# Rows sorted in SBUF by one-hot matmuls in place of indirect DMAs, with smaller expert blocks and the routing and the convolution issued between them

### What is the reference?

```python
x = x + 0.5 * ffn(layernorm(x))        # W1, b1, W2, b2, Wg, bg
x = x + s4d(layernorm(x))
x = x + 0.5 * ffn(layernorm(x))

def ffn(x):                            # 8 experts, hidden 512, top 2
    gate_scores = softmax(einsum('btc,ce->bte', x, Wg) + bg)
    h = relu(einsum('btc,ech->bteh', x, W1) + b1)
    expert_out = einsum('bteh,ehc->btec', h, W2) + b2
    topk_scores, topk_idx = top_k(gate_scores, 2)
    top_probs = softmax(topk_scores)
    return sum(take_along_axis(expert_out, topk_idx[..., None], 2) * top_probs[..., None], 2)

def s4d(x):                            # 64 states, length 256, 128 channels
    kernel = einsum('dn,dnk->dk', C * B_bar, exp(log_A_bar * k))
    return causal_convolution(x, kernel) + D * x
```

### What does the change do?

- The DRAM table, its fills, its indirect scatters, its loads and the transposes go. For a unit of 256 tokens VectorE builds one-hot matrices of 512 columns, TensorE multiplies x by them, which gives the unit's rows transposed and sorted by expert, ScalarE copies them out, and VectorE copies eight segments of 256 columns, one for each expert, to the places of the experts' rows in SBUF (`xs`).
- Expert blocks have 128 rows; a stage has 39 of them. A block's outputs take one indirect DMA. The row numbers are made by a matmul of one-hot matrices that GpSimd builds.
- The layer norm's output sums to zero over channels, so the last channel's weights are subtracted from the others and that channel carries b1. The gate is multiplied in the same way, from bf16 and fp16 parts. b2 is added by one matmul.
- The loops are unrolled. A list of places says after which block each piece of other work is issued on each engine: the first convolution and layer 2's first routing stand in stage 2, the second ones in stage 3. A piece whose place is behind the last block is issued after the loop.
- The convolution has 4 matmuls for each channel in place of 6, in 8 blocks of 16 channels, and its Toeplitz matrices are loaded for each group in a ring of three. The sums of its kernel are made on GpSimd.

The core of the diff; only added and kept lines are shown after the first hunk:

```diff
-BR = 2 * P
-ROUND = 4
-NB = (TG * P * TOP_K - E) // BR + E
-ROW = 2 * D + 2
-SPARE = NB * BR
-ROUNDS = -(-NB // ROUND)
-STATES_PER_BLOCK = N_STATE // ((ROUNDS - 2) * ROUND)
...
+UNITS = TG // 2
+PAIRS = 2 * P * TOP_K
+NSB = (TG * P * TOP_K - E) // P + E
+SEG = 2 * P
+XCOLS = NSB * P + E * SEG
+WE = 4 * HID + D
...
+class Side:
+    def __init__(self, pieces):
+        self.pieces = pieces
+        self.at = next(pieces, None)
+    def upto(self, block):
+        while self.at is not None and self.at <= block:
+            self.at = next(self.pieces, None)
+    def rest(self):
+        self.upto(10 ** 6)
...
+LAG = 2.5
+def router_places(start, step, sort_step):
+    at = {"stat": start, "stat_step": step, "xn": start + 4 * step + 0.2, "xn_step": step}
+    at["logit"], at["logit_step"] = at["xn"] + 1.5, step
+    at["route"] = at["logit"] + UNITS * step + LAG
+    at["exp"] = at["route"] + 0.5
+    at["prefix"] = at["exp"] + 4
+    at["choice"] = at["prefix"] + 0.5
+    at["sort"], at["sort_step"] = at["prefix"] + LAG + 4, sort_step
+    at["rows"], at["rows_step"] = at["sort"] + 1, sort_step
+    return at
+def conv_places(comb, comb_step, step, conv_step):
+    at = {"comb": comb, "comb_step": comb_step, "cxn": comb + UNITS * comb_step + 0.2}
+    at["rev"], at["rev_step"] = at["cxn"] + 1, step
+    at["conv"], at["conv_step"] = at["rev"] + UNITS * step + 0.5, conv_step
+    return at
+AT1 = {**router_places(0, 0.5, 1.25), "powers": 2, "powers_step": 2, "kernel": 14}
+AT2 = conv_places(4, 0.7, 0.5, 1.2)
+AT2 = {**AT2, **router_places(AT2["conv"] + CBLOCKS * AT2["conv_step"] + LAG, 0.5, 1)}
+AT4 = {"comb": 4, "comb_step": 2}
...
+            load_outputs(0, range(UNITS))
+            for c in range(TRING, CBLOCKS + TRING):
+                load_toeplitz(c)
+            load_outputs(1, range(UNITS))
+            for c in range(CBLOCKS + TRING, 2 * CBLOCKS):
+                load_toeplitz(c)
+            load_outputs(2, range(UNITS))
+            for u in range(UNITS):
+                store_out(0, u)
+            load_outputs(3, range(YG))
+            for u in range(UNITS):
...
+                        pool.wait_ge(s_pos, q + 1)
+                    if n >= IDR:
+                        pool.wait_ge(s_idm, n - IDR + 1)
+                    PL.tensor_scalar(idlo[:, n % IDR, :], iota16[:, 0:P], lof[:, q % 2, k, t:t + 1], None, ALU.is_equal)
+                    PL.tensor_scalar(idv[:, n % IDR, :], iota16[:, 0:NSB], hif[:, q % 2, k, t:t + 1], val[:, k, t:t + 1],
+                                     ALU.is_equal, ALU.mult).then_inc(s_idv, 1)
+            def scatter_outputs(n):
+                q, j = divmod(n, NSB)
+                if j == 0:
+                    pool.wait_ge(s_ids, q + 1)
+                pool.wait_ge(s_ya, n + 1)
+                pool.indirect_dma_start(
+                    out=pair_y[q], out_offset=bass.IndirectOffsetOnAxis(ap=rowid[:, q % 2, j:j + 1].bitcast(U32), axis=0),
+                    in_=ysb[:, n % YS, :], in_offset=None).then_inc(s_yst[n % YS], 16)
+            def experts(q, side=None):
+                for j in range(NSB):
+                    if side:
+                        side.upto(j)
+                    scatter_outputs(q * NSB + j)
+                if side:
+                    side.rest()
...
+            w1_less_last_channel()
+            largest_weight()
+            kernel_sums(range(0, 2))
+            slot_values(0, range(TOP_K * TG))
+            kernel_sums(range(2, 4))
+            experts(0, Side(merged(finish_kernel(), ids_side(1, AT1))))
+            experts(1, Side(ids_side(2, AT2)))
+            experts(2, Side(ids_side(3, AT2)))
+            experts(3)
...
+            def weights_high(hi, st, scale, e):
+                A.activation(hi[:, e:e + 2, :], st.rearrange("p (e h) -> p e h", e=E)[:, e:e + 2, :], ACT.Copy,
+                             scale=scale).then_inc(s_wh, 1)
+            def relu(n):
+                act.wait_ge(s_h, n + 1)
+                if n >= HRING:
+                    act.wait_ge(s_y, n - HRING + 1)
+                A.activation(hh[:, n % HRING, :], HB[n % HRING][:, :], ACT.Relu).then_inc(s_relu, 1)
+            def output(n):
+                act.wait_ge(s_y, n + 1)
+                if n >= YS:
+                    act.wait_ge(s_yst[n % YS], 16 * (n // YS))
+                A.activation(ysb[:, n % YS, :], YB[n % YRING][:, 0:D], ACT.Copy).then_inc(s_ya, 1)
+            def experts(q, side=None):
+                base = q * NSB
+                for j in range(NSB):
+                    relu(base + j)
+                    if j >= 2:
+                        output(base + j - 2)
+                    if side:
+                        side.upto(j)
+                output(base + NSB - 2)
+                output(base + NSB - 1)
+                if side:
+                    side.rest()
...
+            def last_powers():
+                for i in range(4, KCHUNKS):
+                    yield AT1["powers"] + (i - 4) * AT1["powers_step"]
+                    kernel_powers([i])
+            experts(0, Side(merged(last_powers(), router_side(1, AT1))))
+            experts(1, Side(merged(conv_side(0, AT2), router_side(2, AT2))))
+            experts(2, Side(merged(conv_side(1, AT2), router_side(3, AT2))))
+            experts(3)
...
+            def onehots(q, u):
+                n = q * UNITS + u
+                if n >= 2:
+                    dve.wait_ge(s_srt, 2 * n - 2)
+                for h in range(2):
+                    ins = V.tensor_scalar(onehot[:, u % 2, h, :], iota16[:, :], rk[:, 0, 2 * u + h:2 * u + h + 1], None, ALU.is_equal)
+                link(ins)
+                for h in range(2):
+                    ins = V.scalar_tensor_tensor(onehot[:, u % 2, h, :], iota16[:, :], rk[:, 1, 2 * u + h:2 * u + h + 1],
+                                                 onehot[:, u % 2, h, :], ALU.is_equal, ALU.add)
+                ins.then_inc(s_ohu, 1)
+            def place_segments(q, u):
+                n = q * UNITS + u
+                if u == 0:
+                    dve.wait_ge(s_tab, q + 1)
+                    dve.wait_ge(s_xsz[q % 2], 1)
+                    if q >= 2:
+                        dve.wait_ge(s_h, NSB * (q - 1))
+                dve.load(regs, utab[0:1, q % 2, u, :, :].rearrange("p a e -> p (a e)"))
+                dve.wait_ge(s_stg, 2 * n + 2)
+                if n:
+                    dve.wait_ge(s_seg, n)
+                rows = xs[q % 2][0:CH, :, :].rearrange("p n s -> p (n s)").bitcast(I32)
+                src = stage[0:CH, u % 2, :, :].rearrange("p n s -> p (n s)").bitcast(I32)
+                for e in range(E):
+                    a = dve.snap(regs[e], min_val=0, max_val=PAIRS)
+                    b = dve.snap(regs[E + e], min_val=0, max_val=XCOLS - SEG)
+                    ins = V.tensor_scalar(rows[:, bass.ds(b, SEG)], src[:, bass.ds(a, SEG)], 0, None, ALU.bitwise_or)
+                ins.then_inc(s_seg, 1)
...
+            def experts(q, side=None):
+                for j in range(NSB):
+                    expert_hidden(q * NSB + j)
+                    if side:
+                        side.upto(j)
+                if side:
+                    side.rest()
+            def combine(q, u):
+                g, n = q % G, q * UNITS + u
+                dve.wait_ge(s_yg[n % YG], 32 * (n // YG + 1))
+                for k in range(TOP_K):
+                    for h in range(2):
+                        t = 2 * u + h
+                        tile = xa[:, g * TG + t, :]
+                        ins = V.scalar_tensor_tensor(tile, yg[:, n % YG, k, h, :], prob[:, q, k, t:t + 1], tile, ALU.mult, ALU.add)
+                    if k == 0:
+                        link(ins)
+                ins.then_inc(s_comb, 1)
+            def conv_output(m, b):
+                n = m * CBLOCKS + b
+                bk = MB[b % 3][:, :].rearrange("p (c s t) -> p c s t", c=CB, s=2)
+                half = cvt[:, (b % 2) * CB:(b % 2 + 1) * CB, :]
+                dve.wait_ge(s_cv, n + 1)
+                link(V.tensor_copy(half, bk[:, :, 0, :]))
+                ins = V.tensor_tensor(half, half, bk[:, :, 1, :], ALU.add)
+                ins.then_inc(s_cve, 1)
+                if b % 2:
+                    dve.wait_ge(s_cve, n + 1)
+                    c0 = (b - 1) * CB
+                    scale = kinv[:, c0:c0 + 2 * CB].rearrange("p (c a) -> p c a", a=1).to_broadcast([P, 2 * CB, TG])
+                    link(V.tensor_tensor(cvt[:, :, :], cvt[:, :, :], scale, ALU.mult))
+                    dst = xa[:, tiles_of(m), c0:c0 + 2 * CB]
+                    link(V.tensor_tensor(dst, dst, cvt[:, :, :].rearrange("p c t -> p t c"), ALU.add))
+            def choices_side(q, at):
+                norm = ROUTER_NORM[q]
+                if q >= G:
+                    for b in range(CBLOCKS):
+                        yield at["conv"] + (b + 1) * at["conv_step"] + LAG
+                        conv_output(q - G, b)
```

(180 more changed lines are left out.)

1405 lines of the change are left out of this document (586 added, 819 removed).

### What does the profiler show before the change?

The page is one execution under the profiler, slowest core; times in us unless marked ns, Lnnn a source line. Parts: engine busy times, 40 slices in busy tenths (PEclk is TensorE's granted clock), DMA queues, the critical chain, the costliest instruction groups (busy, mean ns, idle before and its releaser), DMA issues.

```text
span 605.5 us, 16175 instructions
## 1 busy us (share of the span) xinstructions
PE 425.9 (70%) x4974; PEld 356.9 (59%) x4975; DVE 405.3 (67%) x1230; ACT 277.9 (46%) x611; POOL 340.4 (56%) x396
## 2 busy tenths in 40 slices
PE   0512221999788988898885993308999879999950
PEld 0501221888666777777682992306888657888840
DVE  8788583599776678999499668703554444766636
ACT  1502440699774555554324603204655535566620
POOL 3006487677777686655100007775777776888650
PEclk9999999999989999999655555557999998999995
DMA  7996012232232799961450401113232323433417
GB/s 216 366 440 246 27 44 83 80 89 83 79 87 80 224 374 329 320 216 45 123 178 2 141 4 44 53 50 89 87 96 78 87 79 89 120 118 111 150 48 208
DMA packets 76338, 81.47 MB, mean 135 GB/s; under 512 B 9128, under 2 KB 67712, under 8 KB 75776
## 3 DMA queue, kind: packets, MB, share of 16 engines
q1 hardware_dynamic: 64048, 55.98, 30.1%
q0 software_dynamic: 11520, 24.73, 11.5%
q10 hardware_dynamic: 720, 0.11, 0.1%
HBM read 45.83 MB, written 34.96 MB: 133 GB/s over the span
## 4 chain that ended last, share of the span: by engine, by line
POOL 32%; issue 28%; PE 17%; DVE 15%; DMA 6%; SPq 1%; ACT 1%; POOLq 0%; DVEq 0%; ACTq 0%
POOL slot_x L465 19%; PE bank L1039 16%; POOL pair_y L476 12%; DVE hsplit L866 2%; DMA xs<-slot_x 2%; DVE xa L906 2%; DMA slot_x<-xrow,slots 2%; DMA pair_y<-ysb,rowid 1%; PE bank L1091 1%; DMA xs<-pair_y 1%; DVE st L690 1%; DVE ysb L873 1%; DVE toep L981 1%; DVE xm L950 1%; PE bank L1060 1%
## 5 line engine op out<-in xcount | busy, mean ns | idle before, releaser
L476 POOL DMA_INDIRECT pair_y<-ysb,rowid x184 | 178.4, 970 | 84.1 <-issue 49.2
L866 DVE SCALAR_TENSOR_TENSOR hsplit<-bank,hsplit 128x512 f16<-128x512 f32 x184 | 122.6, 688 | 64.5 <-ACT hsplit L579 61.3
L1039 PE MATMUL bank<-xt,w1p 128*128 128x256 f16 x1104 | 153.8, 277 | 0.0
L1039 PE MATMUL bank<-w2p,hsplit 128*128 x1472 | 138.7, 248 | 19.2 <-DVE hsplit L866 17.5
L465 POOL DMA_INDIRECT slot_x<-xrow,slots x128 | 128.0, 1000 | 40.2 <-issue 34.4
L1039 PEld LDWEIGHTS bank<-w2p,hsplit 128*128 128x128 f16 x1472 | 115.8, 99 | 35.4 <-issue 26.1
L1039 PEld LDWEIGHTS bank<-xt,w1p 128*128 x1104 | 109.4, 99 | 31.2 <-issue 1.9
L579 ACT ACTIVATE hsplit<-bank 128x512 f16<-128x512 f32 x184 | 107.8, 597 | 39.1 <-PE bank L1039 37.3
L588 ACT ACTIVATE ysb<-bank 128x256 f32<-128x256 f32 x92 | 35.4, 384 | 97.8 <-PE bank L1039 79.3
L572 ACT ACTIVATE xt<-bank 128x512 f16<-128x512 f16 x92 | 54.4, 595 | 41.8 <-PE bank L1091 41.1
L1039 PE MATMUL bank<-sel,b1rows 128*128 x184 | 71.5, 388 | 1.3 <-ACT xt L572 1.3
(11 more groups left out here) (152 smaller groups left out, 445.1 us busy)
## 6 DMA issues: line engine op xcount, KB each, us to landing
toep<-kern_d SPq DMA_DIRECT2D x16, 896.0 KB
slot_x<-toep SPq DMA_DIRECT2D x4, 2967.0 KB, 20.9
xs<-slot_x SPq DMA_DIRECT2D x92, 129.0 KB
yg<-pair_y POOLq DMA_DIRECT2D x32, 128.0 KB
toep<-kern_d SPq DMA_DIRECT2D x2, 2048.0 KB, 8.6
pair_y<-ysb,rowid POOLq DMA_INDIRECT x184, 2.2
xa<-in_L_attn_x_dram SPq DMA_DIRECT2D x4, 512.0 KB, 7.2
toep<-in_L_ffn_W_dram SPq DMA_DIRECT2D x1, 2048.0 KB, 13.2
```

The source lines that it names most:

```text
L476: pool.indirect_dma_start(out=pair_y[layer][g], out_offset=bass.IndirectOffsetOnAxis(ap=row, axis=0), in_=ysb[:, n % YS_RING, a, :], in_of ...
L866: V.scalar_tensor_tensor(hl[:, v % 2, half], HB[2 * (v % 2) + j][:, :], 0.0, hh[:, v % 2, half], ALU.max, ALU.subtract).then_inc(s_hl, 1)
L1039: return nc.tensor.matmul(o, lhsT=a, rhs=b, start=start, stop=stop)
```

### What were the times without the change?

| | before |
|---|---|
| time of the profiled execution | 607.45 us |
| span of its profile | 605.5 us |
| PE busy (matmuls) | 425.9 us, 70%, 4974 instructions |
| DVE busy | 405.3 us, 67% |
| ACT busy | 277.9 us, 46% |
| POOL busy | 340.4 us, 56% |
| mean granted TensorE clock | 0.876 of full |
| DMA packets | 76338, 81.47 MB |

### What was expected?

Before the change, GpSimd's table scatters, TensorE's blocks and the between-layer convolution at the lower clock were taken to limit in turn. After it: start 105 + stages 100 + 140 + 140 + 60 + tail 20 = 565 us, range 515 to 625.

### Faster or slower?

New time over old: 1.502, so slower.

The changed kernel takes 910.9 us (median of 4 runs, 910.29 to 911.27) against 606.4 us for the kernel before in the same session (605.43 to 607.79). The ratio is 1.502, with a 95% interval of 1.4985 to 1.505: 305 us slower, where 565 us had been forecast.

The account below looks back on a forecast made before the run.

Parts of the forecast that it names:

- The pace of a block: Expert blocks on TensorE: 1.5 us for 128 rows, estimated from 3.40 us for 256; a pure stage 39 x 1.5 = 60 us.
- Ahead of the first block: Start of stage 1: one group's sort on VectorE replaces the table scatters, so it still begins at about 105 us.
- The sort on VectorE: Stages 2 and 3: about 40 us of sorting each, behind the last block; some 50 us leave TensorE nearly idle.
- Stages 1 to 3: Stage 1, without convolution, 100 us; stages 2 and 3, held by VectorE's work, with waits about 140 us each.
- Waits of fixed orders for one another: Strongest slower case, stages 1 to 3: TensorE, VectorE, ScalarE waits add 25 us each, 640 us; chance of slower 0.19.
- The tail: End of the kernel after the last stage: with two output buffers some 20 us.

### Why was the prediction wrong?

**The main cause.** Of the causes that were isolated this is the largest: the expert matmuls take their addresses from registers, and with 128-column matmuls the register work between them, not the matmuls, sets TensorE's pace. With the expert of each block fixed when the kernel is built, so that addresses are constants and no register is loaded, the kernel took 809.8 us in place of 910.9, and the stage without side work 57 us in place of 115. With the register instructions kept and only the loads of registers dropped it took 884.9 us. So of the 101 us some 26 are the loads, which stop TensorE for up to 6.3 us, and some 75 the working out of addresses between the matmuls. Two more causes were isolated: the table of row numbers, built by GpSimd and TensorE (850.5 us without it, 60 less), and GpSimd's long sums for the convolution's kernel, which hold VectorE back (883.8 us with short ones, 27 less). The three together brought the kernel to 694.0 us, 217 of the 305 us by which it is slower than before.

**The pace of a block, the largest miss with a known cause.** The prediction halved 3.40 us for 256 rows and put a 128-row block at 1.5 us, 60 us for 39. That assumed that a matmul's cost follows its columns. A block took about 2.6 us, and with the loads of registers 39 of them 115 us; the same 39 blocks stand in each of the four stages. The columns themselves were as cheap as assumed: with fixed experts the 39 blocks ran in 57 us. What wasn't priced is that a block of half the columns has as many addresses to work out: 18 register instructions a block before, 19 after, at 0.11 to 0.12 us from weight load to weight load where one stands between. In the kernel before, matmuls of 256 columns, 108 ns apart, covered them.

**The loads of registers.** Not in the sum at all. The kernel before loads 4 registers at a time, about 1.0 us; the changed one 26, up to 6.3 us. In the stage without side work they are 14.5 of the 115 us. Splitting them into 156 loads of 2 registers made 937.7 us of 910.9.

**The table of row numbers.** The matmul of one-hots that makes each output row's number is not in the sum either, though the diff shows it: 256 instructions on GpSimd with a mean of 0.7 us, 182 us, and 128 matmuls that each wait for two of them. 40 us of it stood alone on the chain behind the blocks of the second stage, and ahead of the first block TensorE's own order put the whole table before the first expert matmul. Part of it hid other work, which is why taking it out gave 60 us and not all of that.

**Ahead of the first block.** 105 us were forecast for the start of the first stage and 147 measured. Without the table it was 136 us, with short sums on GpSimd 140, and with both (and fixed experts) 114. That the sort on VectorE would replace the scatters at no cost in time was near the mark; the table and the sums were left out.

**The sort on VectorE.** Its sizes were right: the 64 segment copies of a stage took 0.31 us each and kept it busy for some 15 us where 27 or less had been said, and the one-hots for 17 us where 15 had been said. So was their place, behind the last block of stages 2 and 3, with TensorE at a clock of 0.53: 56 and 57 us where some 50 had been forecast. That this number came near is in part luck. What ended these stretches was GpSimd's table, which the forecast didn't have; without it they were 45 and 44 us, and then VectorE, busy for 39 of them, did set them. Cutting the second choice's one-hots from 512 to 8 columns and the segment copies from 256 to 8, on top of the other three edits, brought the kernel from 694.0 to 678.0 us only, as ScalarE's copies and VectorE's loads of registers stay.

**Stages 1 to 3.** The forecast 100, 140 and 140 us became 175, 231 and 215. Waits of fixed orders for one another were named as the way to be slower, at 25 us a stage; 75 to 91 us a stage came. With the three edits together the stages took 120, 189 and 185 us, so of the 241 us over the forecast some 127 are the causes above and 114 stay, 20 to 49 us a stage. VectorE's work was summed rightly, about 122 us for stage 2 where 120 were measured; that 140 us would do for it with the waits was not.

**The tail.** 20 us forecast, 24 measured.

**What stays open.** With the three edits the kernel is still 88 us slower than before. Its trace shows two stretches of 42 and 41 us with TensorE at a clock of 0.55 to 0.57, and between them, from 422 to 563 us, 141 us in which the blocks share the in-order engines with the convolution and the norms. In the run with fixed experts alone, the chain of the second stage (300 to 470 us) was made of these, by line; behind the matmuls and the Toeplitz loads none is above 6%:

```profile
by line: PE bank L1086 27.9%; DMA toep<-kern_d 15.3%; DVE hl L873 5.6%; ACT xn L528 5.4%; issue 5.4%; DVE xa L891 4.9%; DVE st L691 3.6%; POOL idlo L465 3.3%; POOL idv L466 3.3%; DMA yg<-pair_y 3.2%; ACT hh L581 2.7%; POOL pair_y L474 2.4%;
```

The loads of the Toeplitz matrices, 15% of it, go through a ring of three. Placing the sort inside the loop wasn't tried, nor were the ring, the order of the convolution's pieces or VectorE's loads of registers. Of the 0.11 to 0.12 us between weight loads the trace gives 46 ns to the register instruction and 49 ns to a pause behind it; what the pause is stays open.

### What carries over to other kernels?

Before blocks are made smaller, count what is paid per matmul and not per column: addresses worked out in registers, loads of registers, waits. Matmuls of 256 columns hid them here, and at half the columns a block was no faster than the register work for its 25 matmuls. Price every new instruction of a change, the small ones on an engine that looked idle too, and ask whether the engine beside it shares its ports; then look which engine's fixed order puts such work ahead of the main loop.

### What did the runs show of the hardware?

- A matmul of 128 columns with its own weights starts 58 ns after the one before with constant addresses, and 84 to 91 ns after it in the changed kernel's mix with register instructions. There a weight load with no register instruction ahead of it starts some 20 ns after the last load, one with a register instruction 110 to 120 ns after it, 46 ns of which are that instruction's own. With 256-column matmuls and register instructions the weight loads are 108 ns apart.
- Loads of registers on TensorE: 4 in about 1.0 us, 26 in up to 6.3 us, 2 in 0.54 us. In the stage without side work each cost its whole length: 124 us with 39 short ones, 115 with three long, 100.5 with one short. On VectorE 16 registers take 1.10 us.
- GpSimd's two-input instructions of 2048 columns take 3.6 and 4.5 us in the mean, and VectorE's one-hots beside them 6.72 us for two in place of 0.61.
